# Sparse graph attention layer: own-word gathers issued apart from the compacted ones, variance on ScalarE, new order inside each slot

### What is the reference?

```python
Wh = h @ W.T
norms = jnp.linalg.norm(Wh, axis=1, keepdims=True)
sim = Wh @ Wh.T / (norms * norms.T + 1e-08)
mask = (adj > 0) | jnp.eye(N, dtype=bool)
alpha = jax.nn.softmax(jnp.where(mask, sim, -jnp.inf), axis=1)
x = _layernorm(x + alpha @ Wh, axis=-1)      # eps 1e-05
```

### What does the change do?

- The gathers of a tile's own two edges are issued in slot t+5, from `J` columns 0 and 1 that get index operations of their own (`own_sh`, `own_i0`, `own_li`, `own_J`). The third gather is issued in slot t+6 and signals a semaphore of its own. VectorE's dot products of columns 0 and 1 come in slot t+6, the one of column 2 in slot t+8; before, all three came in slot t+8.
- `pack` and `find` move from slot t+1 to slot t, TensorE's pack to the end of its slot; the list operations are placed anew, and each batch starts one slot earlier.
- `bn_stats` and `bn_aggr` are gone. The instruction that forms u = x + alpha Wh (scaled) also sums it (`accum_out`); a small operation for each pair of tiles turns the sum into minus the mean, and ScalarE sums the squares around that mean (`deviation`).
- VectorE's and ScalarE's operations are in another order inside the slot. The number of slots stays 47. Left out of the diff below are declarations of tiles and semaphores (`junk` now lies on `WT`, which the projection no longer needs then) and waits added ahead of `mn` and `d0`.

```diff
--- before.py
+++ after.py
@@ -43,15 +43,18 @@
 ROWS = 4
 
 
-AFTER = {"pack": 1, "find": 1, "gather": 6, "product": 7, "dot": 8, "exp": 8, "mask": 9, "spread": 10, "sum": 11,
-         "total": 11, "square": 12, "moments": 12, "var": 13, "shift": 14, "out": 15}
+AFTER = {"pack": 0, "find": 0, "gather": 5, "compact": 6, "product": 7, "dot": 6, "norm": 7, "last": 8, "mask": 8,
+         "exp": 8, "one_hot": 10, "one_hot_v": 9, "spread": 10, "sum": 11, "total": 11, "square": 11, "centre": 11, "deviation": 12,
+         "var": 12, "log": 13, "shift": 14, "out": 15}
 
 OC_V = 14
 
+
 LISTS = [
-    [[], ["p0"], ["r1", "mn"], ["p1", "sm"], ["r2", "d0", "p2", "d1"], ["r3", "lt"], ["v16", "v32"], ["rank"], ["code"], []],
-    [[], ["offc", "end"], ["ge"], ["R"], [], [], ["einf", "s1"], ["hit"], ["hk"], ["red", "sh", "i0"]],
-    [["li", "J"], [], [], [], [], [], [], [], [], []],
+    [[], [], [], [], [], [], [], [], ["mn", "sm"], ["p0", "r1", "d0", "d1", "p1"]],
+    [["r2"], [], ["own_sh", "own_i0", "p2"], ["r3", "lt", "own_li"], ["v16", "v32"], ["own_J", "rank"], ["code"],
+     ["offc", "end"], [], ["ge"]],
+    [["R"], [], [], [], ["einf", "s1"], [], ["hit", "hk"], ["red", "sh", "i0", "li", "J"], [], []],
 ]
 LIST_OPS = [op for part in LISTS for group in part for op in group]
 
@@ -96,7 +99,7 @@
 
     def batches(s, slot):
 
-        return [b for b in range(NB) if last[b] + 1 + slot == s]
+        return [b for b in range(NB) if last[b] + slot == s]
 
     def listed(b, op):
         return len(LIST_OPS) * b + LIST_OPS.index(op) + 1
...
@@ -392,24 +401,31 @@
             norms(1)
             pool.wait_ge(rows_stored, 16 * NC)
 
+            def gather(t, c, landed):
+
+                pool.indirect_dma_start(
+                    out=G[:, t % GR, c, :], out_offset=None, in_=wh_rows,
+                    in_offset=bass.IndirectOffsetOnAxis(ap=J[:, t, c:c + 1].bitcast(U32), axis=0),
+                    bounds_check=N - 1, oob_is_err=False).then_inc(landed, 16)
+
             for s in range(SLOTS):
-                for t in [t for t in tiles(s, "spread") if t < OC_V]:
+                for t in tiles(s, "gather"):
+                    wait(pool, list_s, listed(batch_of[t], "own_J"))
+                    wait(pool, out_done, t - GR + 1)
+                    for c in range(DIRECT):
+                        gather(t, c, gathered[t % GR])
+                for t in tiles(s, "compact"):
+                    b = batch_of[t]
+                    wait(pool, list_s, listed(b, "J"))
+                    if t == BATCHES[b][0] and b + 2 < NB:
+                        norms(b + 2)
+                    gather(t, DIRECT, compacted[t % GR])
+                for t in [t for t in tiles(s, "one_hot") if t < OC_V]:
                     wait(pool, exp_s, t // 2 + 1)
                     wait(pool, list_s, listed(batch_of[t], "einf"))
                     wait(pool, out_done, t - 1)
                     pool.tensor_scalar(Oc[:, t % 2, :], row1_no[:], einf[:, t, E_ROW:E_ROW + 1], we[:, t, 2:3],
                                        ALU.is_equal, ALU.mult).then_inc(o_ready, 1)
-                for t in tiles(s, "gather"):
-                    b, g = batch_of[t], t % GR
-                    wait(pool, list_s, listed(b, "J"))
-                    if t == BATCHES[b][0] and b + 2 < NB:
-                        norms(b + 2)
-                    wait(pool, out_done, t - GR + 1)
-                    for c in range(CH):
-                        pool.indirect_dma_start(
-                            out=G[:, g, c, :], out_offset=None, in_=wh_rows,
-                            in_offset=bass.IndirectOffsetOnAxis(ap=J[:, t, c:c + 1].bitcast(U32), axis=0),
-                            bounds_check=N - 1, oob_is_err=False).then_inc(gathered[g], 16)
 
         @block.tensor
         def _(pe):
@@ -468,6 +484,19 @@
             for s in range(SLOTS):
                 for t in projected(s):
                     project(t)
+                for b in batches(s, 2):
+                    offsets(b)
+                sums(s)
+                for t in tiles(s, "product"):
+                    b = batch_of[t]
+                    j = t - BATCHES[b][0]
+                    wait(pe, list_s, listed(b, "R"))
+                    wait(pe, last_s, t - 1)
+                    pe.matmul(a_ps[t % 2][:, 0:D], R[:, b % 3, j, :], Wh[:, t, 0:D], start=True, stop=True).then_inc(a_done, 1)
+                for t in turned(s):
+                    rowed(t)
+                for b in batches(s, 2):
+                    select(b)
                 for t in tiles(s, "pack"):
                     if t == 0:
                         pe.wait_ge(const_done, 2)
@@ -479,19 +508,6 @@
                         pe.matmul(pack_ps[t % 2][:, 0:WORDS], bit_w[:, q, :], mask[:, t % 2, q * WORDS:q * WORDS + WORDS],
                                   start=q == 0, stop=False)
                     pe.matmul(pack_ps[t % 2][:, 0:WORDS], ones_b[:], bias_rows[:], start=False, stop=True).then_inc(packed, 1)
-                for b in batches(s, 1):
-                    offsets(b)
-                sums(s)
-                for t in tiles(s, "product"):
-                    b = batch_of[t]
-                    j = t - BATCHES[b][0]
-                    wait(pe, list_s, listed(b, "R"))
-                    wait(pe, dot_s, 3 * (t - 1))
-                    pe.matmul(a_ps[t % 2][:, 0:D], R[:, b % 3, j, :], Wh[:, t, 0:D], start=True, stop=True).then_inc(a_done, 1)
-                for b in batches(s, 1):
-                    select(b)
-                for t in turned(s):
-                    rowed(t)
 
             pe.wait_ge(flag_s, 3)
             pe.matmul(off_ps[:, 0:1], ones[:], flag_f[:, 2:3], start=True, stop=True).then_inc(flag_ps, 1)
@@ -576,9 +592,6 @@
                     compare(s, 1)
                 for t in some[cut + 2:]:
                     square(t)
-                for t in tiles(s, "square"):
-                    wait(act, u_s, t + 1)
-                    act.activation(dsq[:, t:t + 1], out_ps[t % 2][:, D:D + 1], ACT.Square, scale=LN_EPS ** 0.5).then_inc(dsq_s, 1)
                 if s == len(PROJ):
                     act.preload_act_table_set("natural_log_exp_and_others")
                     act.wait_ge(self_s, 4)
@@ -590,21 +603,30 @@
                     for c in range(CH):
                         weight = wm[:, t, c:c + 1] if c < DIRECT else wself[:, t:t + 1]
                         act.activation(dg[:, t % 2, c, :], ident[:], ACT.Copy, scale=weight).then_inc(diag_s, 1)
-                for t in tiles(s, "out"):
-                    wait(act, shift_s, t // 2 + 1)
-                    act.activation(X[:, t, :], X[:, t, :], ACT.Identity, scale=rstd[:, t:t + 1],
-                                   bias=nm[:, t:t + 1]).then_inc(yo_ready, 1)
+                for t in pairs(s, "deviation"):
+                    wait(act, centre_s, t // 2 + 1)
+                    for k in range(2):
+                        wait(act, dev_s, t + k - 1)
+                        act.activation(junk_a[:, k, :], X[:, t + k, :], ACT.Square, bias=centre[:, t + k:t + k + 1],
+                                       accum_out=dev[:, t + k:t + k + 1]).then_inc(dev_s, 1)
                 for t in pairs(s, "exp"):
                     wait(act, pair_s, 4 * (t // 2) + 4)
                     act.activation(we[:, t:t + 2, :], sim[:, t:t + 2, :], ACT.Exp).then_inc(exp_s, 1)
                 for t in turned(s):
                     wait(act, x_rowed, t // 2 + 1)
                     act.activation(X[:, t:t + 2, :], x_ps[:].rearrange("p (j d) -> p j d", j=2), ACT.Copy).then_inc(x_kept, 1)
-                for t in pairs(s, "var"):
+                for t in pairs(s, "log"):
                     wait(act, var_s, t // 2 + 1)
                     act.activation(lnv[:, t:t + 2], ve[:, t:t + 2], ACT.Ln).then_inc(ln_s, 1)
                     wait(act, ln_s, t // 2 + 1)
                     act.activation(rstd[:, t:t + 2], lnv[:, t:t + 2], ACT.Exp, scale=-0.5).then_inc(rstd_s, 1)
+                for t in tiles(s, "out"):
+                    wait(act, shift_s, t // 2 + 1)
+                    act.activation(X[:, t, :], X[:, t, :], ACT.Identity, scale=rstd[:, t:t + 1],
+                                   bias=nm[:, t:t + 1]).then_inc(yo_ready, 1)
+                for t in tiles(s, "square"):
+                    wait(act, u_s, t + 1)
+                    act.activation(dsq[:, t:t + 1], out_ps[t % 2][:, D:D + 1], ACT.Square, scale=LN_EPS ** 0.5).then_inc(dsq_s, 1)
 
             with act.If(overflowed(act)):
                 def tile(t):
@@ -708,6 +730,22 @@
                 def without(k, to):
                     done(dve.tensor_tensor(to, level(k), key_p[:, 0:nb, :].bitcast(F32), ALU.subtract))
 
+
+                own_c, edge_c = slice(0, DIRECT), slice(DIRECT, CH)
+
+                def shifted(c):
+                    done(dve.tensor_scalar(key_e[:, 0:nb, c], Kd[:, t0:t1, c].bitcast(I32), 23, None, ALU.logical_shift_right))
+
```

(174 more changed lines are left out.)

### What does the profiler show before the change?

One profiled execution on the slowest core, in us unless ns is written; L12 is line 12 of the kernel. 1 busy time (PEld: TensorE's weight loads), 2 busy tenths in 40 slices (PEclk: granted clock), 3 DMA queues, 4 the chain that ended last, 5 costly groups with the idle time before them and its releaser, 6 DMA issues.

```text
span 257.6 us, 4392 instructions
## 1 busy us (share of the span) xinstructions
PE 193.1 (75%) x1140; PEld 156.6 (61%) x1140; DVE 181.5 (70%) x849; ACT 177.1 (69%) x359; POOL 134.6 (52%) x159
## 2 busy tenths in 40 slices
PE   0999994577856894898789888677577799589650
PEld 0888883446645773786577677555466578467440
DVE  5345453276369648986797898699469879999851
ACT  1367987553971949497969977767777787457671
POOL 7910001000773778478838887871875078777100
PEclk9999999657997999999999999999999899999995
DMA  7999999999999999999999999999999633344321
GB/s 267 430 440 385 426 433 421 439 425 440 425 406 409 411 413 409 409 418 408 402 421 416 417 420 415 407 421 417 416 406 424 251 125 90 79 117 116 86 85 64
DMA packets 15291, 88.94 MB, mean 345 GB/s; under 512 B 3315, under 2 KB 7555, under 8 KB 10144
## 3 DMA queue, kind: packets, MB, share of 16 engines
q1 hardware_dynamic: 9936, 75.76, 71.5%
q0 software_dynamic: 5184, 12.86, 14.3%
q10 hardware_dynamic: 144, 0.02, 0.0%
HBM read 84.26 MB, written 8.42 MB: 360 GB/s over the span
## 4 chain that ended last, share of the span: by engine, by line
DMA 45%; issue 17%; DVE 12%; POOL 11%; PE 8%; ACT 3%; SPq 1%; POOLq 1%; DVEq 0%
DMA adjb<-in_adj 32%; DMA G<-wh_rows,J 14%; POOL G L409 9%; PE pack_ps L479 4%; ACT mask L561 2%; DVE junk L818 2%; DVE info L686 1%; DVE X L858 1%; PE out_ps L456 1%; POOL Oc L400 1%; DVE mask L808 1%; DVE R L773 1%; SPq L307 1%; PE out_ps L454 1%; PE info_bank L443 1%
## 5 line engine op out<-in xcount | busy, mean ns | idle before, releaser
L409 POOL DMA_INDIRECT G<-wh_rows,J x96 | 105.4, 1098 | 29.6 <-issue 27.3
L561 ACT ACTIVATE mask<-adjb,neg_half 128x1536 bf16<-128x1536 int32 x64 | 97.4, 1565 | 23.2 <-DMA adjb<-in_adj 23.0
L479 PE MATMUL pack_ps<-mask,bit_w 128*128 128x256 bf16 x512 | 67.5, 290 | 29.7 <-ACT mask L561 22.1
L479 PEld LDWEIGHTS pack_ps<-mask,bit_w 128*128 128x128 bf16 x512 | 51.2, 104 | 44.8 <-ACT mask L561 28.0
L425 PE MATMUL out_ps<-WT,X 128*128 128x256 f32 x128 | 29.5, 393 | 6.4 <-DMA X<-in_turned_x 6.4
L818 DVE CUSTOM_DVE_ANT_0 junk<-G,Wh 128x256 f32<-128x256 f32 x64 | 25.7, 421 | 11.8 <-DMA G<-wh_rows,J 11.7
L456 PE MATMUL out_ps<-G,dg 128*128 128x257 f32 x128 | 33.0, 380 | 0.0
L425 PEld LDWEIGHTS out_ps<-WT,X 128*128 128x128 f32 x128 | 24.7, 197 | 10.4 <-issue 6.3
L686 DVE MAX8 info<-pack_ps 128x8 f32<-128x128 f32 x64 | 15.8, 288 | 19.7 <-PE pack_ps L481 19.6
L456 PEld LDWEIGHTS out_ps<-G,dg 128*128 128x128 f32 x128 | 24.4, 190 | 3.4
L658 DVE COPY Wh<-out_ps 128x256 f32<-128x256 f32 x32 | 13.6, 424 | 16.1 <-PE out_ps L425 16.1
(11 more groups left out here) (102 smaller groups left out, 291.9 us busy)
## 6 DMA issues: line engine op xcount, KB each, us to landing
adjb<-in_adj SPq DMA_DIRECT2D x32, 2048.0 KB, 18.8
wh_rows<-Wh POOLq DMA_DIRECT2D x4, 1032.0 KB, 13.2
X<-in_turned_x SPq DMA_DIRECT2D x4, 1024.0 KB, 8.0
out<-X SPq DMA_DIRECT2D x32, 128.0 KB, 2.7
G<-wh_rows,J POOLq DMA_INDIRECT x96, 7.6
WT<-in_turned_w SPq DMA_DIRECT2D x1, 256.0 KB, 2.9
adj_d<-in_adj_own ACTq DMA_DIRECT2D x1, 16.0 KB, 3.1
```

Of the source, the lines that this page charges most:

```text
L409: pool.indirect_dma_start(out=G[:, g, c, :], out_offset=None, in_=wh_rows, in_offset=bass.IndirectOffsetOnAxis(ap=J[:, t, c:c + 1].bitcast ...
L479: pe.matmul(pack_ps[t % 2][:, 0:WORDS], bit_w[:, q, :], mask[:, t % 2, q * WORDS:q * WORDS + WORDS], start=q == 0, stop=False)
L561: part = act.activation(mask[:, t % 2, lo:lo + QA // 2], adjb[:, t % NA, lo:lo + QA // 2], ACT.Sign, bias=neg_half[:, 0:1])
```

### How fast was the old version?

| quantity | value |
|---|---|
| time, median of 3 runs | 259.14 us (258.88 to 259.84) |
| profiled execution, its own time | 259.42 us |
| span of the profiled execution | 257.6 us |
| busy: PE / PEld / DVE / ACT / POOL | 193.1 / 156.6 / 181.5 / 177.1 / 134.6 us |
| granted TensorE clock, mean | 0.948 |
| chain that ended last | DMA 45%, issue 17%, DVE 12%, POOL 11%, PE 8%, ACT 3% |
| DMA moved | 88.94 MB, HBM read 84.26 MB |
| L409 gathers x96 | 105.4 us busy, 1098 ns each, 7.6 us to landing (median) |
| L818 `junk<-G,Wh`: idle before it | 11.8 us, of it 11.7 for the gathers |
| L550 ScalarE square with a sum, 128x256 | 410 ns each |
| GpSimd's longest wait for `J` (L389) after 190 us | 8.5 us |

### What did the forecast say?

The prediction took the adjacency stream to bound the kernel until about 205 us, then VectorE and GpSimd: 8 us of tail, less 1 to 2 for TensorE and last steps and 1 to 2 for the stream, gives 5 us: 254.0 us, range 248.5 to 259.5.

### Did it help?

Run time went up by 0.86%.

The changed kernel takes 261.42 us (median of 15 runs, 260.05 to 262.86) against 258.99 us before (15 runs, 258.52 to 260.56). The ratio is 1.0086, with a 95% interval of 1.007 to 1.0102: slower by 0.9%. The profiled execution of the changed kernel, at 260.05 us, is the shortest of its fifteen, so that its trace shows less of the loss than the median does; its span is 258.3 us against 257.6.

What follows compares the result with a forecast made beforehand.

Steps and rivals of the forecast that it cites:

- the stream's end would not move forward: Adjacency stream, up to about 205 us: bound at 415 GB/s; the change takes no bytes from it, so nothing is gained.
- about ten more gathers: Stream phase: about ten gathers, some 1.3 MB at 415 GB/s, are issued inside it; it may end some 3 us later.
- The failed step: The 53 us behind the stream: VectorE and GpSimd get 8 us of tail, less about 1 to 2 for TensorE and last steps.
- The relief itself: VectorE behind the stream: removed bn_stats and bn_aggr cost 5.9 + 2.4 = 8.3 us; added small operations give back about 2 us.
- ScalarE's price: End of the tail: TensorE and the longer last steps with ScalarE's squares keep about 1 to 2 us of the gain.
- GpSimd's 8 us: GpSimd behind the stream: it starts on the last tiles before 205 us and ends about 8 us earlier.
- The way to the slower side: Own gathers one slot ahead stall VectorE; stream starves over 1 us in each of eight later batches: 262 us; slower: chance 0.13.

### Why was the prediction wrong?

The forecast was 254.0 us, 5 us faster; the kernel became 2.4 us slower by the medians (261.42 for 258.99). The main cause: the tail, some 50 us behind the stream, is bound by several engines one right behind the other, so that relief of the fullest is worth little, and the price of it is paid on the next and once more in the last steps. With VectorE's `bn_stats` and `bn_aggr` simply left out of the kernel before it took 257.71 us for 259.11; with ScalarE's squares around the mean left out of the changed kernel it took 258.41 us for 260.73. So the relief brought 1.4 us where it had no price, and the price is 2.3; made alone in the kernel before, the move of the variance to ScalarE cost 0.7 us (259.84 for 259.16). The gathers apart, alone, cost 0.9 us (260.06), for a reason that no run separates, and both in the old order 1.5 us (260.69). The rest, up to 0.9 us of the 2.4, is between the new order and the scatter of the medians.

- **That the stream's end would not move forward** held: 413 GB/s from 140 to 180 us for 415 before, with the DMA engines full until 200 us in both kernels. That about ten more gathers would fall into it and push it back by 3 us was over-sized. By 204.5 us GpSimd had issued 74 gathers, and 72 before, since it then waited 7.1 us for the next batch's indices; the last tile's mask stood 0.9 us later.
- **The failed step: that 8 us less for VectorE and GpSimd are 8 us less of tail**, with 1 to 2 us taken off for TensorE and the last steps. VectorE was busy 9.9 of 10 us from 220 to 230 us, and that was read as: it alone sets the pace. TensorE's load was taken from the same window, 6.5 of 10 us; in the next one it was nearly full too (columns: stretch, length, busy PE, PEld, DVE, ACT, POOL, clock, DMA share, GB/s; kernel before):

```profile
230.00:240.00 10.00, 9.53 (x42) 7.31 (x41) 9.93 (x58) 7.60 (x28) 7.32 (x8) 1.00 0.43 116
```

The runs show the others close behind VectorE. Relieve VectorE, and the last sum of u = x + alpha Wh moves from 248.5 us to 247.2, while the chain of waits goes round through VectorE and ScalarE in 4.28 us for a pair of tiles. Add squares to ScalarE, and it repeats its diagonals, squares and outputs every 4.66 us a pair with hardly a gap. Take the squares away again, and TensorE's weighted sums stand end to end from 235.9 to 247.7 us, at 4.3 us a pair with the products of the compacted rows. In nine of the eleven profiles of this study the last u starts between 247.2 and 249.1 us; in the other two it is later.
- **The relief itself was over-sized too.** The forecast took the summed durations, 5.9 + 2.4 = 8.3 us in the tail, less 2. But these durations overlap: a `bn_stats` of 0.42 us is followed by the next instruction after 0.34, a `bn_aggr` of 0.17 us after 0.09, so the fourteen of the tail held VectorE for 6.0 us. Against that stand the second instruction that reads the sum of u (83 ns, 32 of them), the mean (173 ns, 16 of them), and four list operations done twice a batch, whose busy time over the kernel grew by 7.4 us in summed durations. From 207 to 250 us the three add about 4.5 us in summed durations, where the forecast had 2. VectorE's busy time fell by 4.1 us in the whole kernel, and by 1.3 us from 200 to 250 us. That an operation with an accumulated output is two instructions is in the Trainium skill, page "VectorE: DVE Perf Modes", section "Two Vector instructions with no wait between them"; the trace agrees, with one DVE_READ_ACCUMULATOR of 83 ns for each sum of u.
- **ScalarE's price was under-sized.** The forecast gave TensorE and the squares in the last steps 1 to 2 us together, and the squares nothing ahead of the last steps. ScalarE got 14.2 us in the whole kernel and 5.7 us from 200 to 250 us; a square is 496 ns, where the squares of the projection took 410, with 187 ns for an instruction that reads its sum, and a pair of tiles holds the engine for 0.98 us. It stands ahead of the next diagonals, which the weighted sums wait for. A part of the price lies behind the last u, where the squares of the last pair stand between the last sum and its output: from there to the end of the span it was 9.7 to 10.3 us in the five profiles with these squares and 8.9 to 9.3 us in the six without them. In the profile with the variance alone moved to ScalarE all of the loss lies there (10.2 us for 9.1 before), as the last u was not later.
- **GpSimd's 8 us were 2.4 us** (last gather done at 237.0 for 239.4 us), since by 204.5 us it was only two gathers ahead; and they were no use: where the gathers ended 2.9 us earlier and the variance stayed on VectorE, the last u did not move.
- **The way to the slower side that the forecast named did not come about**, though its 262 us is near the measured 261.4: that is luck. VectorE did wait for gathers, but 12.2 us in sum (6.9 and 5.3) for 11.7 before, and the stream was not starved.
- **The order of the slots** is open. With the variance on VectorE the new order took 262.03 us for 260.06 in the old one, with overlapping intervals; with the variance on ScalarE the two orders are alike (ratios to the kernel before of 1.0086 and 1.0057 against 1.0061). That VectorE waits for exponentials inside the slot in which they are made did not turn out to be its price: with the weights taken a slot later the kernel took 262.10 us for 260.73, again with overlapping intervals.
- **TensorE's clock is a rival for a part of these differences**, and no run separates it. Of eighteen executions of the kernel before, taken beside the run without the squares, the eleven with a mean granted clock of 0.940 or more took 257.3 to 259.5 us, the seven with 0.934 or less 259.8 to 261.0. With `bn_stats` and `bn_aggr` left out the clock was lower, 0.929 for 0.946 in the medians, so that the 1.4 us may be less than the relief is worth at an equal clock. The changed kernel had 0.936. The two profiles in which the last u starts after 251 us are the only two with a granted clock under 1.00 from 230 to 240 us (0.93 and 0.83). Whether the change makes the clock fall, or the clock falls by chance, stays open.

The way of reading is the one in the Trainium skill, page "Perfetto Trace Analysis", section "Identifying the Most-Contended Engine", which takes the busiest engine by its occupancy and starts there, and warns that busy matmuls say little on how far TensorE is from its limit. Here the engine at 9.9 of 10 us was the right one to name, yet leaving the work out altogether brought 1.4 us. Of the warning this case shows neither side clearly: TensorE was busy 6.5 of 10 us in the window that the forecast looked at, but 9.5 of 10 in the next, and that is the stretch in which its sums stood end to end once the squares were gone from ScalarE.

### What carries over to other kernels?

Before work is moved off a full engine, measure what its relief is worth by leaving the work out altogether: here that run gives 1.4 us, and a way of moving it that costs more elsewhere cannot pay as long as the rest runs as it did there. Then add up, for one tile of the stage that ends last, what each of the other engines does, and in each window of that stage and not in one alone; in this case ScalarE and TensorE came within a quarter of the full engine (34.3 and 39.7 us against 44.3 of the last 50), and the work moved to ScalarE brought less than it cost. Look also at what will stand behind the last tile, where nothing hides it: about 1 us here. Take an engine's relief from the starts of its instructions and not from their summed durations, and count the small instructions that a fused sum or a split list brings. Compare the granted clock of the runs as well as their times.

### What did the runs show of the hardware?

- On VectorE the next instruction started about 0.08 us before the recorded end of the one ahead of it (`bn_stats` 0.42 us, next start after 0.34), so that summed durations overstate the time held by small instructions up to twofold (`bn_aggr` 0.17 and 0.09).
- ScalarE's square of 128x256 with a summed output took 496 ns with a bias read for each partition (the squares around the mean) and 410 ns without one (the squares of the projection); each is followed by an instruction of 187 ns that reads the sum. That the bias makes the difference was not tested.
- In the tail TensorE fell to half clock (1.2 GHz for 2.4) for some microseconds in several profiles and not in others of the same kernel: the granted clock was 1.00 from 220 to 230 us in the first profile of the changed kernel and 0.83 in the second. Two matmuls of a weighted sum took 0.86 us at half clock and 0.45 at full clock. The second execution was 0.55 us longer and its last u 1.1 us later; that the clock alone makes this difference was not tested. By the Trainium skill, page "TensorE: Matmul & The Clock Gate", section "HAM oscillation — how this bites in real kernels", waits between bursts of matmuls bring TensorE back to half clock. No run here tests it, and the busy time of the stretch does not tell the two profiles apart: 6.7 of 10 us in the first and 6.6 in the second.
